# Interleaved attention in groups of two steps, a bias product over 128 rows, and reciprocal sums spread by bf16 products

**Profiler page.** How to read it: one execution, slowest core, us unless ns; L and a number is a source line. 1 busy time by engine, 2 the same in 40 slices (tenths; PEclk the granted TensorE clock), 3 DMA queues, 4 the chain that set the end, 5 groups by cost and what they waited for, 6 DMA issues and landing times.

```text
span 4471.5 us, 70083 instructions; the slowest of 8 cores (4449.5 to 4471.5 us)
## 1 busy us (share of the span) xinstructions
PE 4010.7 (90%) x22249; PEld 1677.2 (38%) x22588; DVE 1931.1 (43%) x3073; ACT 2429.3 (54%) x5843; POOL 692.2 (15%) x1012
## 2 busy tenths in 40 slices
PE   4668976899999999899999999899989999899888
PEld 2112522335333353334433353334533353334433
DVE  4355453225542446325552346324453256423662
ACT  3565345644577446755577446764467446774031
POOL 3010121200230012201221012201121002200130
PEclk8556988999999999999999999999999999999999
DMA  7886878864423653254422643246522643235535
GB/s 184 207 223 211 198 161 139 154 219 155 160 100 121 211 188 117 91 190 174 179 100 92 230 175 133 90 158 209 186 88 97 227 165 142 100 131 188 210 137 188
DMA packets 98450, 718.10 MB, mean 161 GB/s; under 512 B 11672, under 2 KB 11720, under 8 KB 22064
## 3 DMA queue, kind: packets, MB, share of 16 engines
q1 hardware_dynamic: 82128, 617.04, 39.7%
q0 software_dynamic: 15968, 96.56, 10.4%
HBM read 715.59 MB, written 69.26 MB: 176 GB/s over the span
## 4 chain that ended last, share of the span: by engine, by line
PE 75%; DMA 8%; DVE 6%; ACT 5%; issue 4%; another core or an unknown queue 1%; POOL 1%; ACTq 0%; DVEq 0%; SPq 0%; POOLq 0%
PE ps L449 10%; PE ps L578 10%; PE ps L596 10%; PE ps L492 9%; PE ps L530 7%; PE ps L275 6%; PE ps L261 6%; DMA ring<-wb 4%; PE ps L247 3%; PE ps L307 3%; PE ps L467 3%; ACT E L666 2%; PE ps L511 2%; PE ps L453 2%; DMA wb<-tmp 2%
## 5 line engine op out<-in xcount | busy, mean ns | idle before, releaser
L666 ACT ACTIVATE E<-ps,mcols 128x512 bf16<-128x512 f32 x2048 | 1384.2, 682 | 581.8 <-PE ps L261 579.0
L261 PE MATMUL ps<-qpk 64*128 64x512 bf16 x2048 | 540.0, 414 | 128.4 <-ACT E L666 120.6
L492 PE MATMUL ps<-ring,H 128*128 128x512 bf16 x1978 | 471.9, 382 | 29.6 <-DMA ring<-wb 22.7
L578 PE MATMUL ps<-H,ring 128*128 128x512 bf16 x1987 | 485.0, 387 | 13.4 <-DMA ring<-wb 7.9
L449 PE MATMUL ps<-ring,xqT 128*128 128x512 bf16 x2000 | 483.6, 382 | 4.1 <-DVE rsT L993 1.3
L275 PE MATMUL ps<-E,V 128*64 128x512 bf16 x2048 | 452.3, 438 | 33.8 <-DVE raw L872 33.3
L596 PE MATMUL ps<-ring,H 128*128 128x512 bf16 x1994 | 465.0, 380 | 3.8 <-issue 1.1
L1374 DVE TENSOR_TENSOR H<-tmp 128x512 bf16<-128x512 f32 x256 | 178.8, 699 | 565.7 <-ACT tmp L837 565.6
L666 ACT ACTIVATION_READ_ACCUMULATOR E<-ps,mcols 128x1 f32 x2048 | 407.0, 199 | 0.0
L261 PEld LDWEIGHTS ps<-qpk 64*128 64x128 bf16 x2048 | 122.4, 94 | 622.1 <-issue 613.1
L987 DVE TENSOR_REDUCE hst<-H 128x1 f32<-128x512 bf16 x256 | 175.4, 685 | 262.3 <-ACT H L775 262.3
(11 more groups left out here) (206 smaller groups left out, 4659.0 us busy)
## 6 DMA issues: line engine op xcount, KB each, us to landing
ring<-wb SPq DMA_DIRECT2D x542, 1024.0 KB, 5.4
wb<-wc POOLq DMA_DIRECT2D x32, 1024.0 KB, 22.5
H<-wl SPq DMA_DIRECT2D x13, 2048.0 KB, 25.3
wb<-tmp POOLq DMA_DIRECT2D x18, 1024.0 KB, 13.8
out<-xA POOLq DMA_DIRECT2D x32, 512.0 KB, 4.4
xA<-x POOLq DMA_DIRECT2D x28, 512.0 KB, 7.9
x<-wl SPq DMA_DIRECT2D x5, 2048.0 KB, 15.4
xA<-wl SPq DMA_DIRECT2D x4, 2048.0 KB, 27.2
```

The costliest lines, as they stand in the source:

```text
L261: e.matmul(Sps[a][:], qv[64 * a:64 * a + 64, pr, kb, :], qv[64 * a:64 * a + 64, pr, 4 * qr:4 * qr + 4, :], start=True, stop=True).then_inc ...
L492: ins = e.matmul(pss[b][:], hqT[p][:, fb * 256 + i * 128:fb * 256 + i * 128 + 128], ring[w % RING][:, (fb % 4) * 1024 + hf * 512: (fb % 4) ...
L578: ins = e.matmul(ps[:], ring[w % RING][:, (fb % 4) * 1024 + k * 128: (fb % 4) * 1024 + k * 128 + 128], ymT[:, k * 512:(k + 1) * 512], star ...
L666: e.activation(out=E[:, es + 512 * a:es + 512 * a + 512], in_=Sps[a][:], func=AF.Exp, scale=1.0 / 32.0, bias=mcols[:, 2 * pr + a:2 * pr + ...
```

**Timings so far.**

| what | from the profile |
|---|---|
| TensorE matmul / ScalarE / VectorE / GpSimd busy | 90% / 54% / 43% / 15% |
| mean granted TensorE clock, cores 0 to 7 | 0.935 to 0.937 |
| chain that ended last, by engine | PE 75%, DMA 8%, DVE 6%, ACT 5%, issue 4% |
| score products L261, each | 414 ns, 2048 of them; waited 120.6 us for the exponentials L666 |
| value products L275, each | 438 ns, 2048; waited 33.3 us for DVE's copy of the sums' tile, L872 |
| exponential of 128x512, L666 | 682 ns, its accumulator read 199 ns, overlapping |
| ScalarE idle before each relu of the fk stage (2392 to 2403 us) | 0.28 to 0.84 us of a 2.5 us unit |
| TensorE waiting for the sum of weights, L436 | 43.7 us, 2 waits |
| TensorE waiting for the mixes, L530 on L1088 | 20.4 us, 8 waits |
| chunk 0's largest waits of the chain for weights (ring from wb) | 26.9, 40.5, 37.3 and 41.9 us |

**Computes.**

```python
xn = layernorm(x)
q = xn @ wq.T + bq                      # 16 "heads" of 64, keys = values = q
attn = softmax(q @ q.T / 32) @ q        # 2048 keys per head
x = x + attn @ wu.T + bu + bitlinear(gelu(bitlinear(xn, w1, b1)), w2, b2)   # 1024 -> 4096 -> 1024
xn = layernorm(x)
k, v, r = (mixes of xn and its shift) @ Wk, Wv, Wr
x1 = xn + (sigmoid(r) * wkv_scan(k, v)) @ Wo
yn = layernorm(x1)
rwkv = x1 + sigmoid(yn @ Wfr) * (square(relu((yn + shift(yn)) / 2 @ Wfk)) @ Wfv)
x = x + rwkv + round(xn / s) * s @ (ternary - 1).T + bias
```

**Patch.**

- The score and value products of a chunk threaded between dense units come in groups of two steps: four score products, then four value products, after every second unit. Chunk 0's attention keeps one step after the other, with the values two steps behind the scores. The score banks go from two to four; the dense banks go from four to three, and the bank used for transposes is gone (transposes take score banks or dense banks).
- The bias product has 128 rows: rows past the sixth are zero in both operands, written once.
- The reciprocal sums are split into three bf16 terms on VectorE (`z3`), transposed once per pair of heads, and spread by bf16 products of a 0/1 selector with the transposed tile.
- f2 and fv are computed one column half after the other, two accumulators at a time, with w2 and Wfv laid out for it; u takes two token tiles at a time. The evictions move with them.
- In chunk 0's attention the products that sum the weights' absolute values come after steps 40 and 102 instead of 30 and 94.

```diff
-NSTEP = 136
-ZB_AT = {68: (0, 0), 70: (0, 1), 72: (0, 2), 74: (0, 3),
-         131: (1, 0), 132: (1, 1), 133: (1, 2), 134: (1, 3)}
+NGRP = 70
+ZB_AT = {35: (0, 0), 36: (0, 1), 37: (0, 2), 38: (0, 3), 66: (1, 0), 67: (1, 1), 68: (1, 2), 69: (1, 3)}
+ZT_AT = {34: 0, 65: 1}
...
-    b1s = nc.dram_tensor("b1s", [6, FF], BF16, kind="Internal")
+    b1s = nc.dram_tensor("b1s", [128, FF], BF16, kind="Internal")
...
-    Dps, Tps, Sps, Aps = PS[0:4], PS[4], PS[5:7], PS[7]
-    TB = [ps[:].bitcast(BF16) for ps in (Tps, Sps[0], Sps[1])]
-    TH = [ps[:].bitcast(F16) for ps in (Tps, Sps[0], Sps[1])]
-    b1rows = [tmp[0:6, 512 * i:512 * i + 1024].bitcast(BF16) for i in (3, 7)]
+    Dps, Sps, Aps = PS[0:3], PS[3:7], PS[7]
+    b1rows = [tmp[:, 512 * i:512 * i + 1024].bitcast(BF16) for i in (3, 7)]
...
-    more = {35: 4, 63: 2, 71: 1, 79: 1}
+    more = {35: 2}
     steps = []
     for u in range(144):
         lo = steps[-1].stop if steps else 0
-        steps.append(range(lo, min(NSTEP, lo + 1 + more.get(u, 0))) if u >= 8 else range(0))
-
-
-    XN_AT = {(0, 15): 0, (1, 3): 1, (1, 7): 2, (1, 11): 3}
+        now = (0 if u < 8 else u % 2 or lo >= 65) + more.get(u, 0)
+        steps.append(range(lo, min(NGRP, lo + now)))
+
+    XN_AT = {(0, 1, 15): 0, (1, 0, 7): 1, (1, 1, 3): 2, (1, 1, 9): 3}
...
+    def cleared(e, key):
+
+        if key in done:
+            e.wait_ge(s_bank[bank[key] % 4], bank[key] // 4 + 1)
+        else:
+            e.wait_ge(s_tev, tdone[key])
+
+    def place(key):
+
+        if key in done:
+            return Dps[bank[key] % 4], s_bank[bank[key] % 4]
+        return Sps[tbank[key]], s_tev
+
...
     def tensor_prog(e):
-        n = {"m": 0, "d": 0, "t": 0, "w": 0, "r": 0}
-        last = [0, 0, 0]
+        n = {"m": 0, "t": 0, "w": 0, "r": 0}
+        free, uses = [0, 1, 2], [0, 0, 0]
+        last = [0, 0, 0, 0]
 
         def mark(ins):
             n["m"] += 1
             ins.then_inc(s_mm, 1)
             return n["m"]
 
-        def take_bank(key):
-            k = n["d"]
-            n["d"] += 1
-            if k >= 4:
-                e.wait_ge(s_bank[k % 4], k // 4)
-            bank[key] = k
-            return Dps[k % 4]
-
-        def take_t(key, wide=False):
-
-            i = n["r"] % 3 if wide else 0
-            n["r"] += wide
+        def take_bank(key, hold=False):
+
+            b = free.pop(0)
+            if not hold:
+                free.append(b)
+            if uses[b]:
+                e.wait_ge(s_bank[b], uses[b])
+            bank[key] = 4 * uses[b] + b
+            uses[b] += 1
+            return Dps[b]
+
+        def give(key):
+            free.append(bank[key] % 4)
+
+        def take_s(key):
+
+            i = n["r"] % 4
+            n["r"] += 1
             if last[i]:
                 e.wait_ge(s_tev, last[i])
             n["t"] += 1
             tdone[key] = last[i] = n["t"]
             tbank[key] = i
-            return i
+            return Sps[i]
 
         def weights(unit):
             k = n["w"]
...
+            pr, qr, kb = s // 64, (s // 16) % 4, s % 16
+            if s == 0:
+                q_ready(cc)
+                if max(last):
+                    e.wait_ge(s_tev, max(last))
+            for a in range(2):
+                if G >= 2:
+                    e.wait_ge(s_exp, 2 * G - 3 + a)
+                e.matmul(Sps[2 * (s % 2) + a][:], qv[64 * a:64 * a + 64, pr, kb, :],
+                         qv[64 * a:64 * a + 64, pr, 4 * qr:4 * qr + 4, :],
+                         start=True, stop=True).then_inc(s_S, 1)
+
+        def values(cc, s):
+            G = 128 * cc + s
+            e.wait_ge(s_exp, 2 * G + 2)
+            pr, qr, kb = s // 64, (s // 16) % 4, s % 16
+            quarter = 8 * cc + s // 16
+            if kb == 0 and quarter:
+                e.wait_ge(s_raw, quarter)
+            if s == 0:
+                cleared(e, ("V", cc, 3))
+            es = (G % 2) * 1024
+            for a in range(2):
+                i = e.matmul(Aps[64 * a:64 * a + 64, :], vv[:, pr, kb, 64 * a:64 * a + 64],
+                             E[:, es + 512 * a:es + 512 * a + 512], start=(kb == 0),
+                             stop=(kb == 15), tile_position=(0, 64 * a), skip_group_check=True)
+            i.then_inc(s_av, 1)
+
+        def step(cc, g):
+
+            if cc:
+                for s in (2 * g, 2 * g + 1) if g < 64 else ():
+                    scores(cc, s)
+                for s in (2 * g - 2, 2 * g - 1) if 1 <= g <= 64 else ():
+                    values(cc, s)
+            else:
+                for s in (2 * g, 2 * g + 1) if g <= 64 else ():
+                    if g < 64:
+                        scores(cc, s)
+                    if g:
+                        values(cc, s - 2)
+            if g in ZB_AT:
+                pr, qr = ZB_AT[g]
+                ps = take_bank(("zb", cc, pr, qr))
+                if qr == 0:
+                    cleared(e, ("zt", cc, pr))
                 for jj in range(4):
                     for a in range(2):
-                        i = e.matmul(Tps[64 * a:64 * a + 64, jj * 128:(jj + 1) * 128],
-                                     bass.AP(zi, 32 * pr + 16 * a + 4 * qr + jj, [[64, 128], [0, 64]]),
-                                     idf[:], start=True, stop=True, tile_position=(0, 64 * a),
-                                     skip_group_check=True)
-                i.then_inc(s_t, 1)
+                        i = e.matmul(ps[64 * a:64 * a + 64, jj * 128:(jj + 1) * 128],
+                                     bass.AP(sel, 16 * a + 4 * qr + jj, [[32, 128], [0, 64]]),
+                                     zT[:, 128 * pr:128 * pr + 128], start=True, stop=True,
+                                     tile_position=(0, 64 * a), skip_group_check=True)
+                done["zb", cc, pr, qr] = mark(i)
+            if g in ZT_AT:
+                pr = ZT_AT[g]
+                ps = take_bank(("zt", cc, pr))[:].bitcast(BF16)
+                e.wait_ge(s_zi, 2 * cc + pr + 1)
+                done["zt", cc, pr] = mark(e.matmul(ps[:, 0:128], z3[:, 128 * pr:128 * pr + 128], idb[:],
+                                                   is_transpose=True, start=True, stop=True))
 
...
-        for s in range(NSTEP):
+        for s in range(NGRP):
             step(0, s)
-            if s in (30, 94):
-                m = s // 94
-                take_t(("tot", m))
+            if s in (20, 51):
+                m = s // 51
+                ps = take_bank(("tot", m))
                 e.wait_ge(s_ws, m + 1)
-                e.matmul(Tps[:, 0:1], onesf[:], wsum[:, 16 + m:17 + m], start=True,
-                         stop=True).then_inc(s_t, 1)
+                done["tot", m] = mark(e.matmul(ps[:, 0:1], onesf[:], wsum[:, 16 + m:17 + m], start=True, stop=True))
...
                     if fb % 4 == 0 and t == 0:
                         e.wait_ge(s_b1[fb // 4], 16 * (c + 1))
                     done["f1", c, fb, t] = mark(e.matmul(
-                        ps[:], rsT[0:6, t * 128:(t + 1) * 128],
+                        ps[:], rsT[:, t * 128:(t + 1) * 128],
                         b1rows[fb // 4][:, (fb % 4) * 512:(fb % 4) * 512 + 512], start=False, stop=True))
                 freed[w] = n["m"]
 
-            e.wait_ge(s_tev, tdone["zb", c, 1, 3])
+            cleared(e, ("zb", c, 1, 3))
             for hf in range(2):
-                pss = {}
-                for jh in range(2):
-                    w = weights(WU + 2 * hf + jh)
-                    for j8, t in u_order(hf, jh):
-                        j, a = 8 * jh + j8, t % 2
+                w = [weights(WU + 2 * hf), weights(WU + 2 * hf + 1)]
+                for q in range(2):
+                    pss = {}
+                    for j, t in itertools.product(range(16), (2 * q, 2 * q + 1)):
+                        a, wj = t % 2, ring[w[j // 8] % RING]
                         if j == 0:
                             pss[t] = take_bank(("u", c, hf, t))
                         i = e.matmul(pss[t][:], qv[64 * a:64 * a + 64, t // 2, j, :],
-                                     ring[w % RING][64 * a:64 * a + 64, j8 * 512:(j8 + 1) * 512],
+                                     wj[64 * a:64 * a + 64, j % 8 * 512:(j % 8 + 1) * 512],
                                      start=(j == 0), stop=(j == 15))
                         if j == 15:
                             done["u", c, hf, t] = mark(i)
-                        if c + 1 < NCH and t == 3 and (hf, j) in XN_AT:
...
                     h_after(c, jj)
 
             for p in range(2):
-                e.wait_ge(s_tev, tdone["hT", c, p, 7])
+                cleared(e, ("hT", c, p, 7))
                 pss = {}
-                for ru in range(8):
-                    w = weights(W2 + ru)
-                    for n8, (fb, b) in enumerate(by_bank(ru)):
-                        i, hf = b // 2, b % 2
+                for hf, ru in itertools.product(range(2), range(4)):
+                    w = weights(W2 + 4 * hf + ru)
```

(137 more changed lines are left out.)

247 lines of the change are left out of this document (113 added, 134 removed).

**Forecast.** The prediction took TensorE to bound the kernel after the first chunk. Shape changes 137, bias 53 and spread 25, less 12 for the later sum and 10 for banks and mixes, made 193 us, so 4283 us, range 4235 to 4345.

**Outcome.** Faster: a run takes 6.7% less time than it did.

The changed kernel takes 4163.85 us (median of 4 runs, 4161.65 to 4215.07) against 4476.25 us: a ratio of 0.933, 95% interval 0.926 to 0.940. The forecast was 4283 us with a range of 4235 to 4345 us; the gain, 312 us, is 1.6 times the 193 us forecast.

What follows compares the result with a forecast made beforehand.

Steps and rivals of the forecast that it cites:

- follow one another almost without waits: After the first chunk, TensorE's dense units hardly wait, so whatever shortens its queue shortens the chunk; no us for waits.
- the changes of shape: Attention steps in groups of two halve them: about 0.17 us per step, 21 us per chunk, 137 us in all.
- the spread: Spreading the reciprocals took 77.3 us of TensorE; half goes, but half the places lie where ScalarE is busy: 25 us.
- 22 set aside for losses: 12 us for the later sum of the weights, 10 us for three dense banks and VectorE's mixes.
- gain this in full: Chunks 1 to 6 each save the whole 21 us; chunk 0 perhaps 11 us, chunk 7 nothing.
- The bias product: In f1, 128 rows in place of six save 7.5 us per chunk, 53 us over seven chunks, nothing in the first.
- it should not take over: ScalarE has idle time in the fk stage, so it should not become the bound; no us set against it.
- The later sum of the weights: In the start, the sum comes up to ten steps later twice: 12 us of chain lost.
- Three dense banks instead of four: Fewer dense banks, and VectorE's mixes with less time ahead of them: 10 us lost together.
- The way to a slower time: Dense units wait for ScalarE's eviction behind four exponentials, 0.5 us for 448 groups: about 4600 us; chance of slower 0.04.

**Why the prediction was right in direction and too small.**

**The main cause.** The kernel went from 4476 to 4164 us because TensorE's queue lost two things at once: changes of shape between products, and waits for ScalarE's exponentials. Measured by runs that undo or do one part, by fastest runs: leaving the extra attention steps out of the old schedule gives 42 us; letting a score product run two exponentials ahead instead of one (four score banks instead of two) gives 79 us in the new schedule with one step per unit; putting two steps together after every second dense unit, so that four score products and four value products stand together, gives 108 us; the bias product with 128 rows gives 54 us; the bf16 spread of the reciprocals gives 19 us. These make 302 of the 312 us.

**The step that failed.** The forecast held that after the first chunk the dense units "follow one another almost without waits", and so its sum, 193 us, had no term for TensorE's waits for the exponentials. The runs put 79 us on running two exponentials ahead and 42 us on the extra steps, together 121 us; the forecast fell short by 119. That the two agree so well is luck: the misses of the other terms nearly cancel (29 us too much for the changes of shape and 6 for the spread, against 22 set aside for losses and 10 not assigned).

| from | to | us | gain | per chunk, 1 to 6 |
|---|---|---|---|---|
| kernel before | without the extra steps | 4474.1 to 4431.7 | 42 | 6.6 |
| that | changed kernel with one step per unit and the wait of two banks | 4431.7 to 4348.5 | 83, of it bias 54, spread 19 | 13.2 |
| that | the wait two exponentials back | 4348.5 to 4269.3 | 79 | 11.2 |
| that | two steps per group: the changed kernel | 4269.3 to 4161.65 | 108 | 16.4 |

The 54 and 19 us were measured at the changed kernel; if they hold in the second row, 10 us there are not assigned. The lengths of the chunks are the surer measure: chunk 1 begins over 20 us earlier on some cores of a run than on others, while the cores mostly agree within 1 us on the length of a chunk. By the last column, bias (6.5 us) and spread (2.1 us) leave 4.6 of the 13.2 us per chunk, 28 us in six chunks, without a cause that was tried.

**Changes of shape: right, and a little too large.** The forecast read some 0.17 us saved per step off one period of the fk stage, 21 us per chunk and 137 us in all. The period fell by 0.165 us per step as read, but one step per unit instead of two costs 108 us, not 137. What was too large is that chunks 1 to 6 "gain this in full", 21 us each: they gained 16.4 us in the mean (480.6 to 464.2). In chunk 2 the first ternary pair gained nothing (18.4 us in both), and in its fr stage, with three ScalarE passes per unit beside the exponentials, the grouped kernel is 2 us slower than the one with one step per unit (27.5 against 25.5 us). The count of changes carries the cost: with scores and values alternating in the same schedule, a group has two changes more and a chunk takes 10.6 us longer; with one step per unit, two steps have three changes more and a chunk takes 16.4 us longer. Over the 64 groups of a chunk that is 0.083 and 0.085 us per change in the mean, 0.11 us where nothing else holds TensorE (4.88 against 4.65 us for a group with its two dense units). The Trainium skill, in "TensorEngine Tiling (Array Packing)", section "Key Properties", says that a change of the tiling mode drains TensorE; the traces do not show a drain as such, but fit one that costs up to 0.11 us here.

**The bias product: right, its total partly by luck.** Forecast 7.5 us per chunk and 53 us; with six rows alone put back the kernel took 4215.3 us, 54 us more, 6.5 us per chunk in f1. The forecast was a little high for chunks 1 to 7 (6.5 us each make 46) and put the part before them at nothing; there the run with six rows was 8 us later on the cores compared (chunk 1 began at 987.4 instead of 979.7 us), 6 us later in the mean of the eight cores. The two offset. The product itself takes as long with six rows as with 128 (0.39 and 0.38 us); the 0.21 us come from the starts around it.

**The spread of the reciprocals: right in sign, 25 forecast, 19 measured.** TensorE's products fell from 77.3 to 31.0 us with the transposes, but the transposes wait 35.5 us in all for VectorE's split. In chunks 1 to 6 the gain is 2.1 us per chunk, 13 us; the rest lies in the start, which varies more than that from core to core.

**The overlooked term: the waits for the exponentials.** The forecast took one stage, fk, where ScalarE was idle 0.28 to 0.84 us per unit, and concluded that "it should not take over". The table of the profile before had 120.6 us of TensorE waiting for exponentials, and 96.6 us of them lay in chunks 1 to 6: 36.0 in fr, 23.9 in k/v/r, 24.4 in wo and the ternary pair before it, 10.6 in the first ternary pair, 1.8 in f2. In fr ScalarE had little room: it was busy for 29.1 of 32.9 us in chunk 2. With two score banks a score product could not start before the exponential one step back was done, so any delay of ScalarE stopped TensorE, and its dense products behind it. With four banks it need only wait for the one two steps back: with the new schedule at one step per unit, waits in chunks 1 to 6 fell from 72.0 to 10.2 us when this alone was changed, and the time by 79 us.

In k/v/r of the kernel before ScalarE was not short of time. Its program has the stage's first eviction ahead of the exponentials, and that eviction waits for VectorE's last mix, for which ScalarE stood idle 8.56 us:

```profile
1721.82 0.60 ACT L807 ACTIVATE tmp<-ps 128x512 f32<-128x512 f32 x1 [8.56 <-DVE xnT L1088]
1722.32 0.68 ACT L666 ACTIVATE E<-ps,mcols 128x512 bf16<-128x512 f32 x1
```

TensorE's longest waits, 3.76 to 3.91 us once per chunk, end with these exponentials and make 22.7 of the 23.9 us. They did not return when the wait of two banks was put back into the new schedule, and 28.4 of that run's 72.0 us lay in the first ternary pair. So the 79 us are the price of that wait in the new schedule; they do not show what the old waits in k/v/r cost.

**Why 79 us is not just the waits.** Between the same two runs the waits for the exponentials differ by 62 us, but other waits, above all for VectorE's mixes, move the other way: all listed waits of chunks 1 to 6 are 76 us without the wait of two banks and 100 us with it, while these chunks take 67 us longer. A part of the rest is TensorE's clock: by the clock records the half clock (a granted clock of 0.50) covers 41.0 us of these chunks without that wait and 71.7 us with it. How the remainder divides is not shown. Timeline of TensorE in the kernel before, k/v/r stage of chunk 2, where the clock falls behind a wait:

```profile
1723.23 1.25 PE L261 MATMUL ps<-qpk 64*128 64x512 bf16 x2 [3.76 <-ACT E L666]
1724.41 0.64 PE L275 MATMUL ps<-E,V 128*64 128x512 bf16 x2
1724.98 3.60 PE L530 MATMUL ps<-xnT,ring 128*128 128x512 bf16 x8
...
1732.35 1.90 PE L530 MATMUL ps<-H,ring 128*128 128x512 bf16 x7
```

and the busy time of the engines there (stretch, length, then PE, PEld, DVE, ACT, POOL with counts, granted clock, DMA share, GB/s):

```profile
1716.50:1723.30 6.80, 3.04 (x15) 1.00 (x13) 4.67 (x11) 1.48 (x4) 0.00 (x0) 1.00 0.00 1
1723.30:1730.10 6.80, 6.66 (x18) 1.71 (x18) 4.79 (x7) 3.32 (x10) 1.35 (x3) 0.50 0.00 0
```

In the first of these stretches TensorE was busy for 3.04 of 6.8 us, at full clock (2.4 GHz); in the next the granted clock was 0.50 (1.2 GHz), and eight products took 3.60 us instead of some 1.9. By the clock records, the half clock covered 130 us of chunks 1 to 6 in the kernel before and 72 us in the changed one. The Trainium skill, in "TensorE: Matmul & The Clock Gate", Part 1, says that a gate lets half of the clock's pulses through when the engine has not been busy; the two stretches agree.

**The extra steps.** The old schedule put four more steps at the ends of the second ternary pair, wo and fr, where two or three stand together and each waits for the exponential of the one before. Leaving only these out took 42 us off the kernel before (4474.1 to 4431.7 us); the forecast had no term for it.

**What was feared.** The later sum of the weights: the pause between VectorE's sums and the quantisation that needs them grew by 7 us for w1 and by 4 us for w2, and f1 of chunk 0 began at 409.0 instead of 400.5 us (10 us later in the mean of the eight cores); forecast 12. No run put the places back. Three dense banks instead of four: in chunks 1 to 6 fr products waited 10.8 us for ScalarE to empty a bank, and u products 8.7 us for VectorE (6.7 us in u and q before); 10 us were set aside for the banks and VectorE's mixes together. A run with four dense banks was not made, so how much of this is the missing bank is not shown. The way to a slower time, half a microsecond for each of 448 groups, did not happen: these waits are some 20 us in six chunks.

**What stays open.** The k/v/r stage is 6 us per chunk shorter than before even with one step per unit and the wait of two banks (64.1 against 70.3 us for the old kernel without the extra steps), although the bias and the spread of the reciprocals lie in other stages. One reason may be that TensorE reaches it later, since that run waits more in the first ternary pair before it (22.2 against 19.1 us). The evictions of f2 in column halves, and the copy of the value sums, which VectorE made between its mixes before and makes behind them now, may both relieve VectorE there; neither was tried alone.

**What to carry to other kernels.**

Read a period in every stage, not in the best one: a group of waits that is named in the profile (96.6 us on one line) needs a term in the sum or a reason to stay. Look also at what the awaited engine did: in k/v/r it was idle behind a third engine, by its program order. When small products of another shape are threaded between dense ones, put like with like, and let the producer run two results ahead of a slower consumer; a wait on TensorE can cost its own length and then dense products at half the clock. A product with few rows in a chain of full ones may be worth padding with zero rows: here it gave 54 us, for loads of 512 KB instead of 24.

**What was not expected of the hardware.**

A six-row product takes as long as one of 128 rows (0.39 and 0.38 us), and costs 0.21 us more only through its neighbours. With the wait of two banks put back, the half clock came behind waits of at most 1.08 us: after steps that left TensorE busy for 4.04 of 6.40 us the granted clock fell to 0.50, and eight dense products took 3.30 instead of 1.90 us. And with one step per unit and four banks TensorE waited for exponentials 10.2 us in six chunks, less than the 20.5 us of the faster grouped kernel: the grouped kernel wins in spite of more waiting.
